# A cross-attention and mixture-of-experts block on one core: earlier token loads and reciprocals, and the experts' first tokens prepared in the attention's tail

### Which function is being tuned?

```python
def latent_attention(x, kv_c):          # 16 heads, x is the layer norm of the residual
    q_big = einsum('bshk,hkq->bshq', (x @ Wq.T).reshape(b, s, H, K), w_kc_q)
    q_r = einsum('bshq,hqr->bhsr', q_big, W_qr)
    k_r = einsum('bld,hdr->bhlr', kv_rope, W_kr)
    attn = softmax(einsum('bhsr,bhlr->bhsl', q_r, k_r), axis=-1)
    ctx_c = einsum('bhsl,bld->bhsd', attn, kv_rope)
    return einsum('bhsd,hkd->bshk', ctx_c, w_kc_kv).reshape(b, s, H * K) @ Wo.T

def routed_experts(h):                  # 32 experts of rank 16, two chosen for a token
    sc = h @ Wr.T
    g = softmax(sc) * top2_mask(sc);  g = g / (g.sum(-1, keepdims=True) + 1e-8)
    out = einsum('bts,btsr,srh->bth', g, einsum('bth,shr->btsr', h, U), V)
    return out * (0.9 + 0.2 * (g @ sigmoid(attr @ Wa[0]))[..., None])

x = x + latent_attention(layernorm(x), ctx)
x = x + routed_experts(layernorm(x))
```

### What was edited?

- The loads of the next batch's first two token tiles are issued at the start of the attention's block, and the wait for the stores of keys and values moves from before the first pair to where the next batch's keys are loaded.
- In every unit VectorE inverts the sum of that unit, behind the split of the unit two before and the addition to the residual; so far it inverted the sum of the unit before, ahead of everything else. The addition moves ahead of the context's low part.
- In the last quad of the last iteration the output products alternate between two PSUM banks, and wait only for the addition of the tile before the last.
- The statistics, the normalization, the transposes and the splits of the experts' first two tiles (and the statistics of the next two) move into steps of the attention's tail. The experts' block begins with the products with U. The buffers for it share memory with the attention's.

```diff
@@ -967,6 +967,20 @@
         "raw_r": sb("e_rawr", [P, KC, E]),
         "r_w": sb("e_rw", [P, KC, 4, E], F32R),
         "x_first": sb("l_xraw_or_e_xfirst", [P, TPB, D]),
+        "pT_or_work": sb("l_pT_or_e_work", [P, 2, 2, TPB, S], F32R),
...
@@ -976,6 +990,41 @@
         "r_hi": sem("e_r_hi"),
         "r_lo": sem("e_r_lo"),
     }
+
+
+def expert_views(e_in):
+
+    work = e_in["pT_or_work"][:].rearrange("p s a c n -> p (s a c n)")
+
+    def parts(a):
+        return a.rearrange("p (s c a n) -> p s c a n", s=2, c=KC, a=2)
+    return {
+        "xT": parts(work[:, :8 * D]),
+        "hT": parts(work[:, 8 * D:12 * D]),
+        "xn": e_in["prob_or_rows"][:, :2, :],
+        "hid": e_in["prob_or_rows"][:, 2:, :],
+        "u_w": e_in["xT_or_u"],
+        "v_w": e_in["kst_or_v"][:].rearrange("p s h a n -> p (s h) a n"),
+        "r_w": e_in["r_w"],
+    }
+def expert_statistics(dve, e_in, q, tiles):
+
+    s, first, done = q % 2, 5 * q, e_in["stats_done"]
+    for t in range(2):
+        dve.bn_stats(e_in["stats"][:, s, t, :], tiles[t]).then_inc(done, 1)
+    for t in range(2):
+        dve.wait_ge(done, first + t + 1)
+        dve.bn_aggr(e_in["mv"][:, s, t, :], e_in["stats"][:, s, t, :]).then_inc(done, 1)
+    dve.wait_ge(done, first + 4)
+    dve.tensor_scalar(e_in["var_eps"][:, s, :], e_in["mv"][:, s, :, 1], LN_EPS, None, ALU.add).then_inc(done, 1)
+
+
+def expert_power(pool, e_in, q):
+
+    pool.wait_ge(e_in["stats_done"], 5 * (q + 1))
+    pool.tensor_tensor(e_in["rstd"][:, q % 2, :], e_in["var_eps"][:, q % 2, :], e_in["half"][:], ALU.pow).then_inc(e_in["rstd_done"], 1)
...
+        def in_tail(n, j):
+            return isinstance(n, int) and n == ITERS - 1 and j >= UNITS
+
+        def out_bank(n, quad, t):
+            return ps_qk if isinstance(n, int) and n == ITERS - 1 and quad == 1 and t % 2 else ps_o
+
         def out_step(n, j):
             at = j - OUT_LAG
...
@@ -1238,6 +1292,8 @@
             x2 = scr["x2"].rearrange("(b t p) c -> b t p c", b=B, p=P)
             x3 = x_out.rearrange("(b t p) c -> b t p c", b=B, p=P)
+            for t in range(2):
+                load_next(0, t)
             sp.sem_inc(kvT_loaded, 16)
             for s in range(2):
                 sp.sem_inc(w_loaded[s], 32)
@@ -1255,8 +1311,6 @@
                 sp.wait_ge(cols_lo, b + 1)
                 sp.dma_start(scr["kvT"][b], flat(cT[:, 2 + b])).then_inc(cols_stored, 16)
             sp.wait_ge(kr_stored, 16)
-            sp.wait_ge(rows_stored, 16 * (B - 1))
-            sp.wait_ge(cols_stored, 16 * (B - 1))
             def batch(b, first=False, last=False):
                 for p in range(HP):
@@ -1266,12 +1320,15 @@
                     if p == HP - 1 and not last:
                         sp.wait_ge(k_mm, HP * (b + 1))
+                        if first:
+                            sp.wait_ge(rows_stored, 16 * (B - 1))
+                            sp.wait_ge(cols_stored, 16 * (B - 1))
                         load_keys(b + 1)
                     if not (last and p >= HP - 2):
                         sp.wait_ge(q_mm, g + 1)
                         load_pair(p % 2, (p + 2) % HP)
-                    if not last and p % 4 < 2:
+                    if not last and p % 4 < 2 and not (first and p < 2):
                         load_next(b, p // 4 * 2 + p % 4)
                     if not last and p % 4 >= 2:
                         store_next(b, p // 4 * 2 + p % 4 - 2)
...
+                if in_tail(n, j):
+                    if j == UNITS + 5:
+                        pool.memset(e_in["half"][:], -0.5).then_inc(e_in["half_made"], 1)
+                        pool.wait_ge(e_in["half_made"], 1)
+                        expert_power(pool, e_in, 0)
+                    if j == UNITS + 20:
+                        expert_power(pool, e_in, 1)
                 k, i = ahead(n, j)
...
@@ -1408,16 +1472,21 @@
                     quad, t, step = at
                     q_index = UNITS // 16 * n + quad
                     products = [(k, x, y) for k in range(QUAD) for x, y in ((0, 0), (0, 1), (1, 0))]
+                    last_quad = isinstance(n, int) and n == ITERS - 1 and quad == 1
                     if step == 1:
-                        after(pe, added, TPB * q_index + t)
+                        after(pe, added, TPB * q_index + t - (1 if last_quad and t else 0))
+                        if last_quad and t == 1:
+                            pe.wait_ge(q_lo, 2 * NP_)
                         if t == 0:
                             pe.wait_ge(c_lo, QUAD * (q_index + 1))
                             pe.wait_ge(out_loaded[quad % 2], 16 * QUAD * (n + quad // 2 + 1))
                     for k, x, y in products[4 * (step - 1):4 * step] if step else ():
                         slot = (QUAD * quad + k) % HEADS
-                        ins = pe.matmul(ps_o[:], cT[:, slot, x, t * P:(t + 1) * P], out_w[:, quad % 2, k, y, :], start=((k, x, y) == products[0]), stop=((k, x, y) == products[-1]))
+                        ins = pe.matmul(out_bank(n, quad, t)[:], cT[:, slot, x, t * P:(t + 1) * P], out_w[:, quad % 2, k, y, :], start=((k, x, y) == products[0]), stop=((k, x, y) == products[-1]))
                     if step == 3:
                         ins.then_inc(out_mm, 1)
+                if in_tail(n, j):
+                    expert_tokens(j)
                 if (np := next_pair(n, j)) is not None:
                     p, slot = np
                     prepare(p, slot, j % 8)
...
+            def expert_tokens(j):
+                if j == UNITS + 16:
+                    pe.wait_ge(exp_done, UNITS * ITERS)
+                    for t in range(2):
+                        pe.wait_ge(e_in["normed"], t + 1)
+                        for c in range(KC):
+                            ins = pe.transpose(ps_s[:, t, c * P:(c + 1) * P], e_xn[:, t, c * P:(c + 1) * P], ident[:])
+                        ins.then_inc(e_in["x_turned"], 1)
...
+            def expert_tokens(j):
+                if (t := j - (UNITS + 16)) in (0, 1):
+                    act.wait_ge(e_in["x_turned"], t + 1)
+                    act.wait_ge(pv_mm, TPB * H * B)
+                    act.activation(e_xT[:, 0, :, 0, t * P:(t + 1) * P], ps_s[:, t, :].rearrange("p (c n) -> p c n", n=P), ACT.Copy).then_inc(e_in["xT_hi"], 1)
             def split_rows(b):
                 act.wait_ge(rope_done, 4 * b + 4)
@@ -1560,7 +1645,7 @@
             for b in range(2, B):
                 split_rows(b)
                 split_cols(b)
-            iterations(act, unit, 10 + KC)
+            iterations(act, unit, 18)
         @block.vector
...
-                if (at := lagged(n, j, 1)) is not None:
-                    invert(n, at)
                 k, i = ahead(n, j)
                 if j < UNITS:
                     dve.wait_ge(s_mm, u + 1)
@@ -1598,22 +1681,25 @@
                     slot, cols = (at // 4) % 2, slice((at % 4) * P, (at % 4 + 1) * P)
                     dve.tensor_tensor(pT[:, slot, 1, :, cols], ps_p[:, at % 2, :].rearrange("p (c n) -> p c n", n=P),
                                       pT[:, slot, 0, :, cols].bitcast(F32), ALU.subtract).then_inc(pT_lo, 1)
-                if j % 4 == 2 and (at := lagged(n, j, PV_LAG + 4)) is not None:
-                    g = HEADS * n + at // 4
-                    dve.wait_ge(c_hi, g + 1)
-                    slot = (at // 4) % HEADS
-                    dve.tensor_tensor(cT[:, slot, 1, :], ps_c[:, (at // 4) % 2, :], cT[:, slot, 0, :].bitcast(F32), ALU.subtract).then_inc(c_lo, 1)
                 if j % 4 == 3 and (at := out_step(n, j - 1)) is not None:
                     quad, t, _ = at
                     q_index = UNITS // 16 * n + quad
                     dve.wait_ge(out_mm, TPB * q_index + t + 1 + TPB)
                     dve.wait_ge(acc_loaded[t], 16 * (q_index // (H // QUAD) + 1))
                     dve.wait_ge(added, TPB * q_index + t) if not isinstance(n, int) or n or quad or t else None
-                    dve.tensor_tensor(acc[:, t, :], ps_o[:], acc[:, t, :], ALU.add).then_inc(added, 1)
+                    dve.tensor_tensor(acc[:, t, :], out_bank(n, quad, t)[:], acc[:, t, :], ALU.add).then_inc(added, 1)
+                if j < UNITS:
+                    invert(n, j)
+                if j % 4 == 2 and (at := lagged(n, j, PV_LAG + 4)) is not None:
+                    g = HEADS * n + at // 4
+                    dve.wait_ge(c_hi, g + 1)
+                    slot = (at // 4) % HEADS
+                    dve.tensor_tensor(cT[:, slot, 1, :], ps_c[:, (at // 4) % 2, :], cT[:, slot, 0, :].bitcast(F32), ALU.subtract).then_inc(c_lo, 1)
                 if (np := next_pair(n, j)) is not None:
                     prepare(np[0], np[1], j % 8)
-                if isinstance(n, int) and n == ITERS - 1 and j >= UNITS:
+                if in_tail(n, j):
                     expert_weights(j)
+                    expert_tokens(j)
                 if i == 1:
                     dve.wait_ge(x_loaded[j // 8], 16 * (n + 1))
...
```

(72 more changed lines are left out.)

### What did one profiled run look like?

The page is one execution under the profiler, slowest core; times in us unless marked ns, Lnnn a source line. Parts: engine busy times, 40 slices in busy tenths (PEclk is TensorE's granted clock), DMA queues, the critical chain, the costliest instruction groups (busy, mean ns, idle before and its releaser), DMA issues. The chain is left out here.

```text
span 1265.1 us, 18091 instructions
## 1 busy us (share of the span) xinstructions
PE 1103.0 (87%) x5493; PEld 819.2 (65%) x5493; DVE 942.9 (75%) x1771; ACT 716.0 (57%) x1451; POOL 444.3 (35%) x410
## 2 busy tenths in 40 slices
PE   5556679988644899999999999999999999978998
PEld 1245444444232677878878788788877878757886
DVE  5889868999553767777777767777777677757874
ACT  4877886776532656565555655656555555622221
POOL 3642004665561434333333334333333343300000
PEclk9966779999766999999999999999999999998999
DMA  8546782010127362673743655554654564111101
GB/s 296 165 155 216 265 284 84 21 47 34 58 54 231 118 200 63 179 241 90 239 153 100 211 186 151 184 177 151 177 168 146 160 213 134 67 52 41 42 34 50
DMA packets 81891, 178.34 MB, mean 141 GB/s; under 512 B 9997, under 2 KB 33063, under 8 KB 81447
## 3 DMA queue, kind: packets, MB, share of 16 engines
q1 hardware_dynamic: 80071, 171.84, 43.3%
q0 software_dynamic: 1760, 5.77, 1.6%
HBM read 108.35 MB, written 34.62 MB: 113 GB/s over the span
## 5 line engine op out<-in xcount | busy, mean ns | idle before, releaser
L1328 POOL TENSOR_TENSOR l_prob<-l_prob,l_rinv 128x512 f32<-128x512 f32 x256 | 266.4, 1041 | 458.9 <-DVE l_rinv L1586 458.9
L1500 ACT ACTIVATE l_pT<-l_psp 128x512 fp32r<-128x512 f32 x256 | 153.5, 600 | 219.0 <-PE l_psp L1391 218.9
L1404 PE MATMUL l_psc<-l_pT,l_kv 128*128 128x512 f32 x768 | 240.6, 421 | 0.0
L1505 ACT ACTIVATE l_prob<-l_pss,l_nmax 128x512 f32<-128x512 f32 x256 | 175.7, 686 | 85.5 <-DVE l_nmax L1595 81.5
L1595 DVE TENSOR_REDUCE l_nmax<-l_pss 128x1 f32<-128x512 f32 x256 | 174.7, 683 | 57.6 <-PE l_pss L1384 55.1
L1599 DVE TENSOR_TENSOR l_pT<-l_psp,l_pT 128x512 fp32r<-128x512 f32 x256 | 176.4, 689 | 46.4 <-ACT l_pT L1500 44.7
L1418 PE MATMUL l_pso<-l_outw,l_cT 128*128 128x512 f32 x768 | 208.2, 394 | 3.1 <-DVE l_acc L1612 3.1
L1391 PE MATMUL l_psp<-ident,l_prob 128*128 128x128 f32 x1024 | 157.7, 277 | 24.1 <-POOL l_prob L1328 22.4
L1391 PEld LDWEIGHTS l_psp<-ident,l_prob 128*128 128x128 f32 x1024 | 123.3, 141 | 76.1 <-POOL l_prob L1328 47.4
L1418 PEld LDWEIGHTS l_pso<-l_outw,l_cT 128*128 128x128 f32 x768 | 143.0, 188 | 39.5 <-DVE l_acc L1612 5.6
L1384 PE MATMUL l_pss<-l_kst_or_e_vw,l_qst 128*128 128x512 f32 x512 | 163.6, 401 | 3.1 <-ACT l_prob L1505 3.1
(11 more groups left out here) (230 smaller groups left out, 1781.5 us busy)
## 6 DMA issues: line engine op xcount, KB each, us to landing
l_kst_or_e_vw<-l_kpair SPq DMA_DIRECT2D x128, 256.0 KB, 4.4
l_outw<-s_b SPq DMA_DIRECT2D x64, 512.0 KB, 6.6
l_aw<-s_a SPq DMA_DIRECT2D x32, 512.0 KB, 3.2
s_b<-w_bparts SPq DMA_DIRECT2D x16, 512.0 KB, 4.1
s_xT<-l_xTnext SPq DMA_DIRECT2D x12, 512.0 KB, 5.0
l_xT_or_e_uw<-s_xT SPq DMA_DIRECT2D x12, 512.0 KB, 4.9
w_outweights<-in_head_weights SPq DMA_DIRECT2D x16, 320.0 KB, 5.1
w_midweights<-in_head_weights SPq DMA_DIRECT2D x16, 288.0 KB, 4.6
```

What stands on the lines that cost most here:

```text
L1328: pool.tensor_tensor(prob[:, j % 4, :], prob[:, j % 4, :], rinv[:, j % 4:j % 4 + 1].broadcast_to([P, S]), ALU.mult).then_inc(normed, 1)
L1404: ins = pe.matmul(ps_c[:, slot, :], kv[:, x, c, :], pT[:, slot, y, c, :], start=(c == 0 and m == 0), stop=(c == TPB - 1 and m == 2))
L1500: act.activation(pT[:, (at // 4) % 2, 0, :, (at % 4) * P:(at % 4 + 1) * P], ps_p[:, at % 2, :].rearrange("p (c n) -> p c n", n=P), ACT.Cop ...
L1505: act.activation(prob[:, j % 4, :], ps_s[:, j % 2, :], ACT.Exp, bias=nmax[:, j % 4:j % 4 + 1], accum_out=rsum[:, j % 4:j % 4 + 1]).then_in ...
```

### How long did it take before?

| what | us |
|---|---|
| median of three runs | 1266.76 |
| lowest and highest | 1266.54 and 1267.12 |
| the profiled execution, its own time | 1266.87 |
| its span in the profile | 1265.1 |
| PE busy in the span | 1103.0 |
| DVE busy in the span | 942.9 |
| ACT busy in the span | 716.0 |
| POOL busy in the span | 444.3 |
| 430 to 1060 us (most of the attention's loop, 630 us): PE busy | 623.05 |
| 1115 to 1145 us (the attention's end, the experts' start, 30 us): PE busy | 21.57 |

### What did the forecast say?

TensorE was taken to bound the attention and the experts' start, busy 623.05 of 630 us in the loop. Savings of 13 + 7 + 1 + 7 = 28 us gave 1239 us, range 1228 to 1249 us.

### Faster or slower?

The edit saved 2.6% of the run time.

The changed kernel takes 1233.05 us (median of four runs, 1231.83 to 1235.09) against 1266.65 us of the kernel before in the same session: a ratio of 0.974, 95% interval 0.972 to 0.9759. The profiled executions have spans of 1233.3 us and 1265.1 us, 31.8 us apart. Five marks that both programs have divide them: the first maxima of the 256 units, the first products for the keys of the third pair of heads, the last maxima, the last addition to the residual, and the experts' first scores reduced on VectorE.

What follows compares the result with a forecast made beforehand.

Steps and rivals of the forecast that it cites:

- The start, 13 us counted: Attention's start: VectorE's 13.42 us stand for a late token tile, with TensorE's 13.20 us, goes; 13 us saved.
- the next transfers would be in time: Attention's start: keys of the second pair, needed some 17 us after the tile, land in time.
- The loop, 7 us counted: Attention loop: most of the transposes' 25.2 us wait for probabilities goes with the earlier reciprocal; 7 us saved.
- some 10 us in all: Attention loop: part of each of 55 waits overlapped running matmuls; about 0.2 us really lost each time.
- VectorE would hardly stand for the exponential: Attention loop: the earlier reciprocal hardly holds VectorE, as the splits wait for ScalarE behind the same exponential anyway.
- the way to a slower time: Attention loop: VectorE falls behind, holding the maxima; 0.2 us in 256 units is 51 us, giving 1297 us; slower 0.04.
- The tail, net 1 us counted: Attention's tail: 2.3 us of gaps between output products go, eight transposes add about 1.2 us; net 1 us saved.
- Three gaps of 0.78 us: Attention's tail: three of the four gaps between output products go, 2.3 us.
- The experts' start, 7 us counted: Experts' products with U: 6.5 us from starting earlier and 1.5 us for slow products, less a little; 7 us saved.
- as the prediction held possible: Experts' start: a little is lost because VectorE must wait for the gate's and the next tiles' loads.
- The 1.5 us counted for the slow products: Experts' start: first products with U took 5.47 us after TensorE had stood, against 3.04 us later; 1.5 us saved.

### Why was the prediction right?

Forecast were 1239 us, 1228 to 1249 us, and measured 1233.05 us. The sign was right, and so were the four places named for the gain: the attention's start, its loop, its tail and the experts' start. The sum of 28 us was short of the 33.6 us measured (31.8 us between the profiles).

**The main cause** of the faster time is two stands of TensorE that are gone. One is a single one of 13 us at the attention's start, where VectorE stood for a token tile whose load SyncE issued only behind its wait for the stores: with the loads and the wait put back the kernel took 1244.71 us, 12.3 us more by the ratios and 11.1 us by the profile. The other is spread over the loop: the reciprocal of a unit stood on VectorE behind splits that wait for ScalarE, so the scaled probabilities came late to the transposes. With it put back the kernel took 1245.46 us, 14.2 us more by the ratios and 12.4 us by the profile. The experts' tiles and the second bank bring the rest: with both left out the kernel took 1240.31 us, 8.6 us more by the ratios and 7.4 us by the stretch behind the last maxima.

**The start, 13 us counted.** Measured 12.9 us up to the keys of the third pair. That the next transfers would be in time was right as well: with the wait for the stores alone put back, first to last maxima took 697.4 us against 698.1 us. What the prediction did not mention at the start is the clock. The granted clock was 0.50 behind the long stand before, and it fell to 0.50 again in the changed kernel, from 398 to 404 us, so that nothing came on top of the stand.

**The loop, 7 us counted.** The prediction took the reciprocal out from behind the splits and expected most of TensorE's 25.2 us of waits for probabilities to go. This is the term that was mis-sized: it measured 11.5 us. The step that failed is the last one, in which "some 10 us in all" (55 waits at about 0.2 us) was cut to 7 without a row that said so. The reciprocal itself is worth more still: between the same two marks, the keys of the third pair and the last maxima, the changed kernel took 675.0 us and 687.6 us with the reciprocal alone put back, 12.6 us more, and the new places of the buffers seem to take some 1 to 2 us back (below). The mechanism was right: the waits fell from 25.2 us to 1.7 us, and placing the reciprocal early in just the four units of eight in which a split follows gave the whole gain (1231.75 us, 697.0 us from first to last maxima). That VectorE would hardly stand for the exponential was right too: its reciprocals waited 11.6 us for ScalarE from 430 to 1060 us before and 12.2 us from 400 to 1040 us after, and the way to a slower time, 0.2 us more in each of 256 units, did not come.

**The tail, net 1 us counted.** Measured 2.2 us. Three gaps of 0.78 us between output products should go, and eight transposes come in. The transposes cost what was counted, about 1 us: with one bank and the transposes the tail took 28.3 us, before 27.3 us. The banks were undervalued, because 2.3 us were the three gaps as the rows show them as idle; from addition to addition a tile is 1.1 us shorter, and with one bank the tail took 3.2 us longer. The Trainium skill, page "Perfetto Trace Analysis", section "Matmuls", says that independent groups should rotate through PSUM banks, so that the emptying of one overlaps the products of the next; this trace agrees, with 3.84 us from tile to tile in one bank and 2.72 us in two.

**The experts' start, 7 us counted.** Measured 6.4 us up to the first scores and 1.1 us behind them, 7.5 us. The products themselves began 6.2 us earlier by the last addition (1.36 us behind it in place of 7.56 us) and took 3.00 us in place of 5.47 us, 8.7 us in all; 2.45 us were given back, as the prediction held possible, because VectorE stood for the gate's weights and the next tiles, loaded only in the experts' block (4.45 and 0.53 us in the rows; no run moved these loads). The 1.5 us counted for the slow products were 2.5 us here; where TensorE still stood ahead of them, in the kernel with only the early loads and the early reciprocal, the same products took 4.11 us, so that this part varies with the execution.

**A debit that was not foreseen.** The products of the probabilities with the values take 424 ns in place of 421 ns at full clock (460 to 1000 us) now that their operand lies in a buffer shared with the experts. With only the early loads and the early reciprocal, and the buffers as before, the keys of the third pair to the last maxima took 672.9 us against 675.0 us, so that the debit is about 2 us; that the buffer's place is the cause was not tried. The debit is contained in the loop's 11.5 us.

Counted by the marks the terms are 12.9, 11.5, 2.2 and 7.5 us, 34.1 us; 2.3 us of drift ahead of the change leave the 31.8 us between the profiles.

### What carries over to other kernels?

Look in the timeline for a load that an in-order queue issues behind a wait that it doesn't need, and for a short operation that feeds another engine but stands behind longer ones that wait themselves: the first cost one stand of 13 us, the second a little every few units, and both came from the order of the program alone (1244.71 and 1245.46 us with either order put back, against 1233.05 us). Size a gap on TensorE by the distance from start to start of the same work in two places, since the idle time of a row leaves out what overlapping matmuls hide (0.78 us shown, 1.1 us lost). Where work is moved ahead of a block, move the loads that its next step needs with it, or the gain is partly given back (2.45 us here, by the rows).

### What did the runs show that was not expected?

- TensorE counts as busy 99.6% of a stretch and is still 1.5% slower with the reciprocal put back: 2706 against 2747 matmuls in 540 us, at a granted clock of 1.00 in both and with the same mean time of a matmul (0.366 and 0.365 us).
- At a granted clock of 1.00 the products with the values took 421 ns with their moving operand in the attention's own buffer (two kernels) and 424 ns in the shared one (six kernels). By the programs only the places of buffers in memory differ for this group; the cause wasn't tried.
- In the changed kernel the granted clock fell from 1.00 to 0.50 between 397 and 398 us and stayed there to 404 us. From 390 to 398 us TensorE had never stood longer than 1.38 us at a time, but it was busy only 1.66 us of the last 4 us. The fall came in all six kernels with the early loads; with the reciprocal put back TensorE was busy 1.61 us of the same 4 us, with a stand of 2.50 us.
